# Attention loop of a transformer block: two slots of work taken as one step on TensorE

### What is the reference?

```python
def attn(x, wq, wk, wv, wo):             # bs=2, S=1024, d=512, 16 heads of 32
    q, k, v = (heads(x @ w.T) for w in (wq, wk, wv))
    q, k = rope(q), rope(k)
    a = einsum('bhqd,bhkd->bhqk', q, k) / sqrt(32)
    a = where(causal, a, -inf)
    return merge(einsum('bhqk,bhkd->bhqd', softmax(a), v)) @ wo.T

def ffn(x, w_gate, w_up, w_down):        # hidden 2048
    return (silu(x @ w_gate.T) * (x @ w_up.T)) @ w_down.T

mod = (silu(c) @ wmod).reshape(2, 6, 1, 512)
sa, ca, ga, sb, cb, gb = mod[:, 0], ..., mod[:, 5]
ga, gb = (sign(g) * max(abs(g), 0.25) for g in (ga, gb))
x = x + ga * attn(layernorm(x) * (1 + ca) + sa, ...)
x = x + gb * ffn(layernorm(x) * (1 + cb) + sb, ...)
```

### Which lines change?

The loop over slots on TensorE becomes a loop over pairs of slots. One step issues the maxima pieces of both slots alternating with the four transposed score products of the next two slots, and then the value products of both slots, one behind the other. The transposed score products run at most two slots ahead of the value products, where they ran three ahead. The plan of the maxima begins, and the maxima are turned, one slot earlier for every pair. The other engines' code stays as it is, but follows `MAX_PLAN`.

```diff
--- before.py
+++ after.py
@@ -67,9 +67,9 @@
 
 
 MAX_FIRST = {9: 6, 10: 6, 11: 6, 12: 2, 13: 2, 14: 2}
-MAX_PLAN = {1: (1, (5, 5, 5, 5, 4), 6), 2: (7, (4, 4, 4, 3, 3, 3, 3), 14)}
+MAX_PLAN = {1: (0, (5, 5, 5, 5, 4), 5), 2: (6, (4, 4, 4, 3, 3, 3, 3), 13)}
 for _pair in range(3, NPAIR):
-    MAX_PLAN[_pair] = (NS * (_pair - 1) - 3, (3,) * 8, NS * (_pair - 1) + 5)
+    MAX_PLAN[_pair] = (NS * (_pair - 1) - 4, (3,) * 8, NS * (_pair - 1) + 4)
 assert sum(MAX_FIRST.values()) == 2 * NMP and all(sum(n) == 2 * NMP for _, n, _ in MAX_PLAN.values())
 EVAC_AT = (6, 11)
 RECIP_AFTER, LOAD_AFTER, DIVIDE_AFTER, HIGH_AFTER, LOW_AFTER = 3, 6, 10, 11, 12
@@ -650,23 +650,28 @@
             for i in range(NT - 2, NT):
                 project_v(i)
             pe.wait_ge(v_out, NT)
-            for slot in range(NSLOT + LAG):
-                items = max_items(slot)
-                for item in items[0:1]:
+            for first in range(0, NSLOT, 2):
+                items = max_items(first) + max_items(first + 1)
+                turned = turn_pair(first)
+                for n in range(2):
+                    if turned is None:
+                        for item in items[n:n + 1]:
+                            score(*item)
+                    if first + 2 < NSLOT:
+                        score_t(first + 2, n)
+                if turned is not None:
+                    turn_maxima(turned)
+                rest = items if turned is not None else items[2:]
+                for n in range(2):
+                    for item in rest[n:n + 1]:
+                        score(*item)
+                    if first + 3 < NSLOT:
+                        score_t(first + 3, n)
+                for item in rest[2:]:
                     score(*item)
-                if 0 < slot and slot + 1 < NSLOT:
-                    score_t(slot + 1, 0)
-                for item in items[1:2]:
-                    score(*item)
-                if 0 < slot and slot + 1 < NSLOT:
-                    score_t(slot + 1, 1)
-                for item in items[2:3]:
-                    score(*item)
-                if slot >= LAG:
-                    weigh_values(slot - LAG)
-                for item in items[3:]:
-                    score(*item)
-                turned = turn_pair(slot)
+                weigh_values(first)
+                weigh_values(first + 1)
+                turned = turn_pair(first + 1)
                 if turned is not None:
                     turn_maxima(turned)
```

### What did one profiled run look like?

One profiled execution on the slowest core, in us unless ns is written; L12 is line 12 of the kernel. 1 busy time (PEld: TensorE's weight loads), 2 busy tenths in 40 slices (PEclk: granted clock), 3 DMA queues, 4 the chain that ended last, 5 costly groups with the idle time before them and its releaser, 6 DMA issues.

```text
span 1119.2 us, 13982 instructions
## 1 busy us (share of the span) xinstructions
PE 1065.5 (95%) x4977; PEld 762.9 (68%) x4977; DVE 499.2 (45%) x1176; ACT 373.2 (33%) x696; POOL 421.8 (38%) x325
## 2 busy tenths in 40 slices
PE   4899997998999998998999999999999999999998
PEld 3688786454444444442678888888888888888886
DVE  5656773675766765760572222222222222222222
ACT  5444422455555544555375111111111111111110
POOL 2434433233223343223247543544254354425310
PEclk9899998899999998999999999999999999999999
DMA  9263545554543644523501010100101010010013
GB/s 360 75 211 109 167 149 172 112 115 96 116 109 87 148 99 94 117 53 105 156 1 57 1 57 1 57 0 0 56 0 56 0 56 0 0 57 1 1 38 113
DMA packets 33493, 89.58 MB, mean 80 GB/s; under 512 B 8208, under 2 KB 8992, under 8 KB 28448
## 3 DMA queue, kind: packets, MB, share of 16 engines
q1 hardware_dynamic: 27760, 61.10, 16.9%
q10 hardware_dynamic: 5680, 27.79, 10.8%
HBM read 63.18 MB, written 21.11 MB: 75 GB/s over the span
## 4 chain that ended last, share of the span: by engine, by line
PE 81%; DMA 8%; DVE 3%; SPq 2%; ACT 2%; issue 2%; POOL 2%; ACTq 0%; DVEq 0%; POOLq 0%
PE wide L716 31%; PE bank L730 16%; PE bank L579 9%; PE wide L503 7%; PE wide L556 5%; DMA o_rec<-rec_scr 4%; PE bank L533 4%; PE bank L519 4%; PE wide L533 2%; DMA wo_st<-wo_dram 2%; PE bank L681 2%; DMA qk_scr<-roped_lo 1%; DMA dens<-x_cols 1%; POOL o_cols L1287 1%; DMA o_cols<-x_cols 1%
## 5 line engine op out<-in xcount | busy, mean ns | idle before, releaser
L865 ACT ACTIVATE probs<-wide 128x512 f32<-128x512 f32 x288 | 156.7, 595 | 101.4 <-PE wide L556 97.7
L1360 POOL TENSOR_TENSOR hid_lo<-hidden,hid_hi 128x1024 fp32r<-128x1024 f32 x32 | 76.8, 2400 | 285.7 <-ACT hid_hi L945 285.7
L1175 DVE TENSOR_TENSOR hidden<-wide,hidden 128x512 f32<-128x512 f32 x64 | 44.2, 691 | 302.9 <-PE wide L716 288.2
L579 PE MATMUL bank<-probs,v_all 128*33 128x512 f32 (+3 forms) x768 | 156.7, 510 | 7.0 <-POOL probs L1257 7.0
L941 ACT ACTIVATE hidden<-wide 128x512 f32<-128x512 f32 x64 | 38.2, 598 | 339.5 <-PE wide L716 335.4
L716 PE MATMUL wide<-h_hi,w_gu_hi 128*128 128x512 f32 x512 | 137.2, 390 | 0.3 <-ACT hidden L941 0.3
L716 PE MATMUL wide<-h_hi,w_gu_lo 128*128 128x512 f32 x512 | 136.9, 389 | 0.0
L716 PE MATMUL wide<-h_lo,w_gu_hi 128*128 128x512 f32 x512 | 136.9, 389 | 0.0
L556 PE MATMUL wide<-qk 98*128 98x512 f32 (+3 forms) x384 | 120.3, 370 | 11.9 <-ACT probs L865 8.9
L1181 DVE TENSOR_TENSOR x_res<-bank,x_res 128x512 f32<-128x512 f32 x128 | 88.5, 692 | 85.5 <-PE bank L730 85.5
L1257 POOL TENSOR_SCALAR_AFFINE_SELECT probs<-probs 128x512 f32<-128x512 f32 (+1 forms) x80 | 44.2, 553 | 184.9 <-ACT probs L865 184.6
(11 more groups left out here) (133 smaller groups left out, 1483.1 us busy)
## 6 DMA issues: line engine op xcount, KB each, us to landing
qk<-qk_scr ACTq DMA_DIRECT2D x45, 512.0 KB, 7.6
wffn_st<-wffn_dram SPq DMA_DIRECT2D x8, 1536.0 KB, 6.3
qk_scr<-roped_hi SPq DMA_DIRECT2D x32, 256.0 KB
qk_scr<-roped_lo SPq DMA_DIRECT2D x32, 256.0 KB
x_t<-x_dram SPq DMA_DIRECT2D x16, 256.0 KB, 6.4
wmod_sb<-wmod_b_dram SPq DMA_DIRECT2D x2, 2048.0 KB, 11.7
o_cols<-x_cols SPq DMA_DIRECT2D x64, 64.0 KB, 2.1
o_rec<-rec_scr SPq DMA_DIRECT2D x16, 256.0 KB
```

What stands on the lines that cost most here:

```text
L579: inst = nc.tensor.matmul(bank[half][64 * u:64 * u + DH + 1, q:q + width], v_all[:, v0:v0 + DH + 1], probs[slot % NPB][:, u * TC + c:u * T ...
L865: nc.scalar.activation(probs[slot % NPB][:, u * TC:(u + 1) * TC], exp_bank[n % NW], ACT.Exp).then_inc(exp_done, 1)
L1175: nc.vector.tensor_tensor(hidden[:, seg], wide[1][:, seg], hidden[:, seg], ALU.mult).then_inc(gated, 1)
L1360: pool.tensor_tensor(hid_lo[p][:, :], hidden[:, :], hid_hi[p][:, :].bitcast(F32), ALU.subtract).then_inc(hid_lo_done, 1)
```

### How long did it take before?

| | |
|---|---|
| time, median of 3 | 1118.76 us |
| lowest, highest | 1116.47, 1120.16 us |
| the profiled execution's own time | 1120.88 us |
| its span in the trace | 1119.2 us |
| mean granted TensorE clock | 0.98 |
| busy: TensorE, VectorE, ScalarE, GpSimd | 1065.5, 499.2, 373.2, 421.8 us |
| busy of 60 us inside attention (300 to 360 us): TensorE, VectorE, ScalarE, GpSimd | 58.31, 40.61, 34.16, 18.41 us |

### Did it help?

About level: a run takes 0.49% more time than it did.

The changed kernel takes 1125.73 us in the median, 1117.9 to 1131.89 us, where the kernel before took 1119.27 us in the same comparison. The ratio is 1.0049 with a 95% interval of 1.0025 to 1.0072: slower by about half a per cent. The profiled execution took 1129.07 us, with a span of 1127.3 us and a mean granted clock of 0.97, against 1120.88, 1119.2 and 0.98 before, so the two traces differ by 8.1 us where the medians differ by 6.5 us.

A forecast was written before the change was run, and what follows sets the result against it. TensorE, busy nearly all the time, was taken to bound attention. Steady steps give back 9 us, the start costs 2 us and late releases and DMA waits 1 us, leaving 6 us: 1112.5 us, range 1103 to 1124 us.

The forecast's parts named there:

- the last term of the sum: In attention, late bank releases by ScalarE's output copies and GpSimd's clearing behind its DMA waits cost perhaps 1 us.
- Bytes, products and their columns stay: For the whole change: data moved, matrix products and their column counts were claimed unchanged; no time was assigned.
- Steady steps: TensorE's attention loop: half as many changes between kinds of product; some 60 steps give back 0.15 us each, 9 us.
- the ring of three banks: Attention loop: the sixth maxima product waits for VectorE's third read, on average 0.15 to 0.2 us a step.
- The start: First attention steps hold 7 to 10 pieces ahead of their value products and VectorE sets them; charged 2 us.
- The strongest way to the other side: Attention: VectorE idles during value products; wait 0.5 us a step against 0.3 us saved, near 1132 us; slower's chance 0.24.

### Why was the prediction wrong?

The forecast was 1112.5 us with 60% for faster; 1125.7 us was measured, slower by 0.5%. (Its own terms, 6 us off 1118.76 us, give 1112.8 us.)

**The main cause.** Once in nine steps ScalarE stands, in its program order, at the high half of the attention output until GpSimd has divided it, and GpSimd until the reciprocals have returned from DRAM. The exponentials, and with them TensorE, stand behind that. TensorE's waits for exponentials in the loop grew from 8.9 to 22.0 us, and in five of six cycles the granted clock fell behind them: after one of 2.7 us it was 0.55, so that the next two slots of value products took 3.3 us in place of 1.85 us. With that wait taken away, by taking the output halves two slots later, the changed kernel ran in 1102.9 us and the kernel before in 1106.0 us: the new order of TensorE loses nothing by itself. With the reciprocals' transfer issued 0.6 to 0.9 us ahead of a 1.5 MB load in place of beside it, in four cycles of six, the same waits fell to 1.2 us, though a new one for a load of the output weights held the kernel at 1118.2 us. Against the 13.1 us more of these waits stand two waits of 7.0 us that went; the mean granted clock of the loop fell from 0.97 to 0.94, by which I estimate up to 10 us of 342 us.

**The step that failed** was the last term of the sum, that late releases by ScalarE and waits of GpSimd for DMA "cost perhaps 1 us". It was set without following the chain. The chain of waits of the kernel before showed transfers of the reciprocals of over 12 us, and TensorE standing for 0.9 us at their end, so that there was no slack: any loss of lead had to come out on TensorE. In one cycle, followed in both traces, the change took 1.0 us of lead (from the output copy to the point at which TensorE stops, 26.6 us before and 25.6 us after) and made the chain 0.8 us longer (26.3 to 27.1 us from the output copy to the high half). The reciprocals were made 0.2 us later against the copy and their transfer left 0.8 us sooner, but in the same moment as the load, and it took 13.9 us in place of 12.3 us. Together that is the 1.8 us by which this wait grew. Two things can have shortened the lead: the steps are shorter, and the transposed products, which ran three slots ahead of the value products throughout, are three ahead at the first value products of a step and two at the second. Neither was isolated.

**"Bytes, products and their columns stay"** was true, and the two halves of the change still had effects of 20 us and more each. The plan of the maxima alone ran in 1101.5 us: it parts the turning of the maxima from the reciprocals on VectorE, so the reciprocals are made 1.1 us sooner, and in three cycles their transfer left 0.7 to 0.8 us ahead of the load and took at most 11.1 us. With the reciprocals one slot later again, the plan alone took 1112.9 us, so their lateness accounts for 11.4 us of it; the rest is not isolated. I had given the plan no term at all. The step of two slots then costs 24 to 26 us on top, with the reciprocals 9.3 us behind the output copy in place of 8.0 us and the waits for exponentials at 22.0 us in place of 2.0 us. Why the step delays them by that much (VectorE has three pieces to read first, and TensorE issues those among four transposed products) was argued, not isolated.

**Steady steps.** In a step of two slots I expected 0.3 us saved, by fewer changes between kinds of products, and 0.15 us paid to the ring of three banks for the maxima pieces. The value products gave 0.13 us a step. The score products, which should have given 0.2 us, took 0.36 us more over eight steps, so that by subtraction I estimate the ring at about 0.24 us a step. No run isolates it, and the waits of TensorE for VectorE that the trace names are 2.1 us in the whole loop. The net is 0.09 us a step where 0.15 us was forecast: right in sign, and 5 to 6 us for the loop where 9 us was the sum.

**The start** was put at 2 us. In the trace it is 3.6 us up to slot 9: TensorE stands 1.7 us at the transposed products of pair 1, until the maxima that were turned half a step before have been placed by DMA (the trace names no releaser; the program has it wait for nothing else there that is late), and the granted clock is 0.52 for 6.5 us behind that. With the first six slots in the old order the trace got this back, but the median (1126.3 us) did not fall, so its price in the median is open.

**The strongest way to the other side**, a ring wait of 0.5 us a step and 1132 us, had the sign and not the mechanism: by the estimate above the ring took half of that, and with the output halves taken two slots later in both kernels the order lost nothing.

### What carries over to other kernels?

Before an order is changed on the engine that sets the end, follow each long chain that ends in an in-order engine feeding it (here copy, gather, reciprocal, DRAM, division, high half), and note its slack in us; where the engine already stands at its end for 0.9 us, any loss of lead comes out on the span. A change made of two parts needs a price for each: here a shifted plan, which looked like bookkeeping, was worth more than the reordering that it served. A small transfer on a chain should leave ahead of a large load, and the transfer that it overtakes must be looked at as well.

### What did the hardware show that I had not expected?

A transfer of 256 KB, issued 0.6 to 0.9 us ahead of 1.5 MB on another queue, was back within 11.1 us, in seven cycles of two kernels; in the same moment, in the changed kernel, it took 13.9 to 14.3 us; 0.9 us behind, in the kernel before, 12.2 to 12.5 us. With no such load it took 8.5 us or less. Why leaving in the same moment is worse than leaving behind was not tested. Waits of TensorE of 0.8 to 1.0 us left the granted clock at 1.00 in the kernel before, and one of 1.7 us there was followed by 0.57. In the changed kernel one of 2.67 us was followed by 3.2 us at 0.55, so that a wait three times as long as 0.90 us cost over four times as much, while one of 2.70 us was followed by 1.00 and cost no more than its length.
